# Eight-core attention and low-rank FFN block: order of the output projection, four x1 row buffers, order of loads and stores in the first projection

## The chip, the cores and the metric

The kernel runs on the 8 cores of one Trainium2 chip. The cores do not talk to each other. Each of the 4 sequences belongs to two cores, and each of these computes every second row of the result (2048 rows). The metric is the device time of the slowest core in microseconds.

## The reference

One post-norm transformer layer over data of 4 x 4096 x 1024 float32, with causal attention of 16 heads of 64 and a feed-forward network whose two weight matrices are each a product through rank 256.

```python
x = _layernorm(x + _L0_attn_ref(x, qkv_w, qkv_b, out_w, out_b), axis=-1)
x = _layernorm(x + _L0_ffn_ref(x, U1, V1, b1, U2, V2, b2), axis=-1)
# attention: softmax(q k^T / 8, causal) v, heads joined, times out_w^T, plus out_b
# ffn: P = x U1; H = gelu(P V1 + b1); Q = H U2; Q V2 + b2
```

## The kernel before, in words

It is written engine by engine; every engine has its own list of work, and semaphores tie them together. Every float32 factor is held as two bfloat16 parts, high and low, and each product is three matmuls (`mm3`, lines 393 to 395).

**First projection.** Heads are handled in 8 pairs. For the first pair, `project(0)` runs alone. The input comes in 8 blocks of 512 columns. SP loads each block in two halves (`load_x32`, 2 MB of float32 in all), ScalarE makes the high part (line 920), VectorE the low part (line 654), SP stores both parts to a scratch in memory (line 292, 2 MB) for the later pairs, and TensorE makes keys, queries and values of the block. `x_high(t + 2)` on ScalarE waits until block t + 2 is loaded and block t is stored, because the two share a buffer. On ScalarE it stands ahead of the eviction of the keys of block t + 1, which TensorE's value products of that block need. Three weight tiles of the second pair (`load_w(1, k)`, 512 KB each) are loaded on the same queue of SP.

**Attention.** 80 steps a pair, each with `scores`, an exponential on ScalarE, a low part on VectorE, and `values` for the step two before. Between scores and values TensorE takes some units of a side job, `pulls(i)` of them. For the first seven pairs this is the projection of the next pair.

**Output projection.** In the eighth pair the side job is `outproj`. It goes over 4 row groups g of 512 rows. B is a small product that spreads the softmax sums. O(g, w) for w from 0 to 3 is the output projection of 128 rows, two halves k of 8 units of 3 matmuls; a unit ends at each `yield`. VectorE adds the residual (line 782) and takes statistics, GpSimd makes the factors (lines 1100 to 1111), ScalarE normalises (line 982), VectorE makes the low part of the normalised rows, x1l (line 791), and T(g, w), two units of 8 small matmuls (lines 542 and 543), transposes it. ScalarE and VectorE evict T into x1T. P(g) is 16 units that multiply x1T of the group with U1. The order is `A_ORDER`, row 0 to 3 with each T one row behind its O, except T(g, 3), which stands right behind T(g, 2), and then P(g). The part of the attention output that O(g) reads, `asb`, has a single buffer of 1792 KB, and SP loads it for group g + 1 (line 330) once O(g, 3) has ended. Group 3 stands in the feed-forward stage.

**Feed-forward stage.** 128 turns m, 32 for a row group: `hidden` (6 matmuls), gelu on ScalarE (line 1030), some units of the side job, `down` for the turn two before (6 matmuls). Its weights lie in four quarters. Quarter q is first read at turn 8q. The quarters 1 to 3 are loaded on SP's queue once `v_att` has come to 32 (line 327), ahead of the store of x1 for row tile 12. `pass_x1` stores a finished x1 row tile, waits for it to land and loads the next residual rows into `xo`. From the second group on the side job is Y, the last product of the group before, to which VectorE adds the x1 rows loaded back from memory (line 377), two buffers of `xo` taking turns.

Of the kernel before, what the change touches and what calls it, by code (L numbers as in the profile page):

```python
# [13 lines left out]
DM = 1024  # L14
T = 4096
# [16 lines left out]
def _tile_order():  # L32

    order = []
    for p in range(NP):
        for t in range(NB):
            order.append(("K", p, t))
            n = spread_in(p, t)
            if n is not None:
                order.append(("B", n))  # L40
            order += [("Q", p, t), ("V", p, t)]
        order += [("M", p, k) for k in range(3)]
    order.append(("B", 27))
    for g in range(G):
        order.append(("B", 28 + g))
        for kind, w in A_ORDER:
# [15 lines left out]
A_ORDER = (("O", 0), ("O", 1), ("T", 0), ("O", 2), ("T", 1), ("O", 3), ("T", 2), ("T", 3), ("P", 0))  # L62
# [22 lines left out]
def pulls(i):  # L85
# [9 lines left out]
    return 267 * (r - 11) // 68 - 267 * (r - 12) // 68  # L95


def ffn_pulls(m):

    if m < FC:  # L100
        return 3
    return 1 if m % FC >= 5 and m % 3 == 0 else 0


def _build():
# [108 lines left out]
    z = z_flat.rearrange("p (a n) -> p a n", n=DM)  # L214
    zh = z_flat.bitcast(BF16).rearrange("p (a n two) -> p a n two", n=DM, two=2)[:, :, :, 1]
# [28 lines left out]
    d_x1s = [sem("d_x1s0"), sem("d_x1s1")]  # L244
    d_yw = [sem("d_y0"), sem("d_y1"), sem("d_y2")]
# [22 lines left out]
    def sync_program(e):  # L268
# [90 lines left out]
        for g in range(G):  # L359
            if g > 0:  # L360
                e.wait_ge(t_tile, TILE["O", g - 1, 3, 1] + 1)
                if g == 3:
                    e.wait_ge(d_st[1], 16 * 14)
                load_asb(g)
            if g == 3:
# [5 lines left out]
            for w in range(4):  # L371
                pass_x1(4 * g + w)
# [18 lines left out]
    def tensor_program(e):  # L391
# [123 lines left out]
        def outproj():  # L515
            spread(27)
            yield
            for g in range(G):
                spread(28 + g)
                yield  # L520
                e.wait_ge(d_wo, 16)
                e.wait_ge(d_asb, 16 * (g + 1))
                for kind, w in A_ORDER:
                    cols = slice(128 * w, 128 * w + 128)
                    for k in range(2):
                        bank = tile((kind, g, w, k))
                        if kind == "O":
                            half = slice(512 * k, 512 * k + 512)
                            for ch in range(CC):
                                s = asb[:, ch] if ch < 7 else ath[g % 2]  # L530
                                if ch == 7:
                                    e.wait_ge(v_att, 29 + g)
                                last = mm3(bank, s[:, 0, cols], s[:, 1, cols], wo[:, ch, 0, half], wo[:, ch, 1, half],
                                           ch == 0, ch == CC - 1)
                                if ch == CC - 1:
                                    last.then_inc(t_tile, 1)
                                yield
                        elif kind == "T":
                            e.wait_ge(v_x1l, 4 * g + w + 1)
                            for j in range(4):  # L540
                                out, src = bank[:, 128 * j:128 * j + 128], slice(512 * k + 128 * j, 512 * k + 128 * j + 128)
                                e.matmul(out, zh[:, (4 * g + w) % 3, src], ident16, start=True, stop=False)
                                last = e.matmul(out, x1l[:, src], ident16, start=False, stop=True)
                            last.then_inc(t_tile, 1)
                            yield
                        else:
                            e.wait_ge(v_ev, TILE["T", g, 3, 1] + 1)
                            e.wait_ge(d_u1, 16)
                            rank = slice(128 * k, 128 * k + 128)
                            for ch in range(CC):  # L550
                                last = mm3(bank, u1[:, ch // 4, 0, ch % 4, rank], u1[:, ch // 4, 1, ch % 4, rank],
                                           x1T[:, 0, ch], x1T[:, 1, ch], ch == 0, ch == CC - 1)
                                if ch == CC - 1:
                                    last.then_inc(t_tile, 1)
                                yield
# [79 lines left out]
    def vector_program(e):  # L635
# [141 lines left out]
        def add_rows(name, ti, k):  # L777
# [4 lines left out]
            e.tensor_tensor(half, bank_of(name), xo[:, ti % 2, 512 * k:512 * k + 512], ALU.add).then_inc(v_ev, 1)  # L782
# [10 lines left out]
        def outproj():  # L793
# [3 lines left out]
            for g in range(G):  # L797
                norm = normalise(28 + g)
                next(norm, None)
                yield  # L800
                for kind, w in A_ORDER:
                    ti, cols = 4 * g + w, slice(128 * w, 128 * w + 128)
                    for k in range(2):
                        name = (kind, g, w, k)
                        if kind == "O":
                            for ch in range(CC):
                                next(norm, None)
                                if ch == 5 and k == 0 and w > 0:
                                    x1_low(ti - 1)
                                if ch == CC - 1:  # L810
                                    e.wait_ge(p_xo, ti + 1)
                                    if ti >= 3 and k == 0:
                                        e.wait_ge(p_x1, ti - 2)
                                        e.wait_ge(t_tile, TILE["T", (ti - 3) // 4, (ti - 3) % 4, 1] + 1)
                                    add_rows(name, ti, k)
                                    if k == 1:
                                        statistics(ti)
                                yield
                        elif kind == "T":
                            if w == 3 and k == 0:  # L820
                                x1_low(ti)
                            e.wait_ge(a_hi, HIGH[name] + 1)
                            e.tensor_tensor(x1T[:, 1, 4 * k:4 * k + 4, cols],  # L823
                                            bank_of(name).rearrange("p (a n) -> p a n", a=4),
                                            x1T[:, 0, 4 * k:4 * k + 4, cols], ALU.subtract).then_inc(v_ev, 1)
                            yield
                        else:
                            for ch in range(CC):
                                if ch == CC - 1:
                                    e.wait_ge(a_hi, HIGH[name] + 1)  # L830
                                    e.tensor_tensor(pt[:, g, 1, k], bank_of(name), pt[:, g, 0, k],
                                                    ALU.subtract).then_inc(v_ev, 1)
                                yield

        def last_product(g):
            for w in range(4):
                k16 = 4 * g + w
                ti = 16 + k16
                for dk in range(2):
                    if dk == 0:  # L840
                        e.wait_ge(d_xow[k16 % 2], 16 * (8 + k16 // 2 + 1))
# [5 lines left out]
                    add_rows(("Y", g, w, dk), ti, dk)  # L847
# [57 lines left out]
    def scalar_program(e):  # L905
# [79 lines left out]
        def outproj():  # L985
            yield
            for g in range(G):
                yield
                for kind, w in A_ORDER:
                    ti, cols = 4 * g + w, slice(128 * w, 128 * w + 128)  # L990
                    for k in range(2):
                        name = (kind, g, w, k)
                        if kind == "O":
                            for ch in range(CC):
                                if ch == 3 and k == 0 and w > 0:
                                    normalise(ti - 1)
                                yield
                        elif kind == "T":
# [209 lines left out]
```

## Time and profile before

| | us |
|---|---|
| median of 3 runs | 2820.14 (2752.41, 2820.14, 2857.9) |
| profiled execution, its own time | 2754.0 |
| its span, slowest core | 2752.4 |
| spans of the cores | 2743.6 to 2752.4 |
| TensorE busy | 2635.8 (96%) |
| VectorE, ScalarE, GpSimd busy | 1395.1, 973.2, 166.5 |
| granted clock, mean over the core | 0.981 |

Busy time is the union of an engine's instructions. The granted clock is TensorE's, 1.00 being 2.4 GHz and 0.50 being 1.2 GHz. The first pair's projection ends at about 144 us of the span, the eighth pair's attention runs from about 1918 to 2282 us, and the feed-forward stage follows.

### The profile page before, as it was taken

What the parts mean: (1) busy time and instruction counts of PE and PEld (TensorE: products, weight loads), DVE (VectorE), ACT (ScalarE), POOL (GpSimd) and SP (SyncE); (2) the same over time, 40 slices, a digit from 0 to 9 for tenths busy, and PEclk for the clock granted to TensorE, in tenths of its full rate; (3) what the DMA queues carried; (4) which work ended last, traced back from release to release, by engine and by line L of the source; (5) the groups of instructions that cost most, each with busy time, mean ns of one, the idle gap of its engine ahead of it and who ended that gap; (6) DMA issues with size and microseconds to landing.
All of it is one profiled execution on the core that took longest, in us unless ns stands there. A gap on an engine that the chain in (4) does not pass through costs nothing.

```text
span 2752.4 us, 57190 instructions; the slowest of 8 cores (2743.6 to 2752.4 us)
## 1 busy us (share of the span) xinstructions
PE 2635.8 (96%) x23184; PEld 1278.6 (46%) x23184; DVE 1395.1 (51%) x1801; ACT 973.2 (35%) x1142; POOL 166.5 (6%) x254
## 2 busy tenths in 40 slices
PE   5999999999999999999999999999989889899997
PEld 4754445444444544454444444544333334344443
DVE  3545546555564655455555645554655454333333
ACT  3334333343343343343433433333323232222222
POOL 0000000000000000000000000000222231101101
PEclk9999999999999999999999999999989999999999
DMA  9823222223223233222232222231411123101112
GB/s 280 283 105 109 96 101 85 82 87 114 97 82 104 78 101 116 100 85 82 82 112 105 82 81 78 94 112 45 167 66 47 43 79 117 62 10 52 46 47 77
DMA packets 44750, 260.66 MB, mean 95 GB/s; under 512 B 4816, under 2 KB 4816, under 8 KB 34256
## 3 DMA queue, kind: packets, MB, share of 16 engines
q1 hardware_dynamic: 44496, 257.00, 27.0%
q8 instruction: 193, 3.16, 0.5%
q14 instruction: 61, 0.50, 0.1%
HBM read 201.40 MB, written 55.57 MB: 93 GB/s over the span
## 4 chain that ended last, share of the span: by engine, by line
PE 92%; DVE 3%; issue 2%; DMA 1%; ACT 1%; POOL 1%; SPq 0%; DVEq 0%; POOLq 0%; ACTq 0%
PE pb L393 19%; PE pb L395 17%; PE pb L394 17%; PE pb L484 15%; PE pb L504 11%; PE pb L511 7%; PE pb L508 4%; PE pb L488 1%; DMA arena<-x_blk 1%; PE pb L411 0%; DVE arena L752 0%; DVE arena L782 0%; DVE arena L823 0%; PE pb L406 0%; DVE bnst L784 0%
## 5 line engine op out<-in xcount | busy, mean ns | idle before, releaser
L393 PE MATMUL pb<-arena 128*128 128x128 bf16 (+2 forms) x3968 | 1044.4, 287 | 51.0 <-DVE arena L654 17.7
L970 ACT ACTIVATE arena<-pb,mneg 128x1024 f32<-128x1024 f32 (+7 forms) x640 | 617.0, 964 | 1216.0 <-PE pb L484 728.5
L394 PE MATMUL pb<-arena 128*128 128x128 bf16 (+2 forms) x3968 | 1039.4, 285 | 0.0
L395 PE MATMUL pb<-arena 128*128 128x128 bf16 (+2 forms) x3968 | 1039.0, 285 | 0.0
L752 DVE TENSOR_TENSOR arena<-arena 128x1024 bf16<-128x1024 f32 (+7 forms) x640 | 667.3, 1047 | 405.1 <-ACT arena L970 404.7
L393 PEld LDWEIGHTS pb<-arena 128*128 128x128 bf16 x3968 | 388.5, 98 | 343.9 <-issue 202.4
L395 PEld LDWEIGHTS pb<-arena 128*128 128x128 bf16 x3968 | 388.7, 98 | 182.6 <-issue 7.2
L484 PE MATMUL pb<-arena 64*128 64x512 bf16 (+7 forms) x3840 | 460.3, 346 | 0.0
L394 PEld LDWEIGHTS pb<-arena 128*128 128x128 bf16 x3968 | 389.4, 98 | 141.2 <-issue 4.5
L504 PE MATMUL pb<-arena 128*64 128x512 bf16 (+7 forms) x2560 | 362.7, 362 | 3.6 <-DVE arena L759 2.2
L511 PE MATMUL pb<-arena,ones 128*32 128x512 bf16 (+7 forms) x2560 | 238.7, 360 | 0.0
L508 PE MATMUL pb<-arena 128*64 128x512 bf16 (+7 forms) x1280 | 221.7, 343 | 4.1 <-DVE arena L752 4.1
L484 PEld LDWEIGHTS pb<-arena 64*128 64x128 bf16 x3840 | 132.2, 95 | 185.9 <-issue 117.8
L1030 ACT ACTIVATE arena<-pb,b1s 128x512 f32<-128x512 f32 x128 | 87.9, 687 | 309.6 <-PE pb L395 309.6
L504 PEld LDWEIGHTS pb<-arena 128*64 128x64 bf16 x2560 | 91.0, 108 | 178.1 <-issue 154.1
L511 PEld LDWEIGHTS pb<-arena,ones 128*32 128x32 bf16 x2560 | 65.9, 93 | 222.6 <-issue 214.6
L854 DVE TENSOR_TENSOR arena<-arena 128x512 bf16<-128x512 f32 x128 | 89.3, 698 | 144.5 <-ACT arena L1030 144.5
L730 DVE TENSOR_TENSOR arena<-pb,arena 128x512 bf16<-128x512 f32 x64 | 44.2, 691 | 202.4 <-ACT arena L956 202.4
L697 DVE SCALAR_TENSOR_TENSOR arena<-pb,qkvb,arena 128x512 bf16<-128x512 f32 x64 | 48.0, 750 | 167.0 <-ACT arena L931 167.0
L1088 POOL TENSOR_SCALAR mrow<-mrow 1x2 f32<-1x2 f32 x8 | 2.8, 350 | 1903.6 <-DVE mrow L742 1903.6
L782 DVE TENSOR_TENSOR arena<-pb,arena 128x512 f32<-128x512 f32 x64 | 44.1, 688 | 142.9 <-PE pb L395 135.7
L664 DVE RECIPROCAL arena<-pb 128x128 f32<-128x128 f32 x128 | 113.4, 923 | 1.2 <-PE pb L407 1.1
(78 smaller groups left out, 1236.5 us busy)
## 6 DMA issues: line engine op xcount, KB each, us to landing
arena<-x_scr SPq DMA_DIRECT2D x56, 2048.0 KB, 9.1
arena<-x_blk SPq DMA_DIRECT2D x16, 1024.0 KB, 16.7
x_scr<-arena SPq DMA_DIRECT2D x8, 2048.0 KB, 11.1
arena<-w_post SPq DMA_DIRECT2D x28, 512.0 KB, 6.1
w_scr<-arena SPq DMA_DIRECT2D x28, 512.0 KB, 2.9
arena<-qkv_wP SPq DMA_DIRECT2D x24, 512.0 KB, 12.2
arena<-x_own SPq DMA_DIRECT2D x16, 512.0 KB, 3.4
arena<-w_scr SPq DMA_DIRECT2D x4, 2048.0 KB, 18.1
```

The costliest lines, as they stand in the source:

```text
L393: e.matmul(out, lh, rh, start=start, stop=False)
L394: e.matmul(out, lh, rl, start=False, stop=False)
L395: return e.matmul(out, ll, rh, start=False, stop=stop)
L484: last = e.matmul(pb[2 * par + h][:, o:512], kk[hp, keys], qq[hp, rows], start=k == 0, stop=k == 2 and not diag)
L504: e.matmul(pb[4][hp, o:512], vk[:, cc, hp], ph[:, h, o:512], start=st, stop=False)
L508: e.matmul(pb[4][hp, o:512], kv.vh[:, cc, hp], pl[:, h, o:512], start=False, stop=end)
L511: last = e.matmul(pb[5][32 * k:32 * k + 32, o:512], ones16[:, 0:32], part[:, o:512], start=first, stop=end)
L664: last = e.reciprocal(rinv[:, cols], bank[:, cols])
L752: e.tensor_tensor(plo[:, i % 3, :, o:512], at[:, i % 3, :, o:512], phi[:, i % 3, :, o:512], ALU.subtract).then_inc(v_lo, 1)
L854: e.tensor_tensor(htl[:, m % 3], gel[:, m % 3], geh[:, m % 3], ALU.subtract).then_inc(v_hl, 1)
L970: e.activation(out=at[:, i % 3, :, o:512], in_=ps[:, 2 * par:2 * par + 2, o:512], func=AF.Exp, bias=mneg[:, p:p + 1], scale=0.125).then_in ...
L1030: e.activation(out=gel[:, m % 3], in_=pb[m % 2], func=AF.Gelu_apprx_tanh, bias=b1s[:, m % FC:m % FC + 1], scale=1.0).then_inc(a_gel, 1)
```

## The change

`A_ORDER` is replaced by `OUT_ORDER`, a list over all four groups. T(g, 3) and P(g) now stand behind O(g + 1, 0), and behind a filler of 8 empty units for the last group. The pulls of the eighth pair go from 267 to 231, and those of turns 0 to 23 of the feed-forward stage from 3 to 4, so that the groups 2 and 3 move partly and further into that stage. SP issues the load of `asb` for the next group ahead of the store of row tile 3, 7 or 11, and the weight quarters behind the store of row tile 11. The x1 rows for Y come into four buffers in the place of x1T, each loaded ahead of the store that is four tiles behind it. In the first projection, the load of block t + 2 stands ahead of the store of block t, and the weights of the second pair are spread over the first three blocks.

```diff
-A_ORDER = (("O", 0), ("O", 1), ("T", 0), ("O", 2), ("T", 1), ("O", 3), ("T", 2), ("T", 3), ("P", 0))
+OUT_ORDER = []
+for _g in range(G):
+    OUT_ORDER += [("B", _g, 0), ("O", _g, 0)]
+    if _g > 0:
+        OUT_ORDER += [("T", _g - 1, 3), ("P", _g - 1, 0)]
+    OUT_ORDER += [("O", _g, 1), ("T", _g, 0), ("O", _g, 2), ("T", _g, 1), ("O", _g, 3), ("T", _g, 2)]
+OUT_ORDER += [("-", 3, 0), ("T", 3, 3), ("P", 3, 0)]
...
-    return 267 * (r - 11) // 68 - 267 * (r - 12) // 68
+    return 231 * (r - 11) // 68 - 231 * (r - 12) // 68
...
-        return 3
+        return 4 if m < 24 else 3
...
+    xr = x1T.rearrange("p s a n -> p (s a n)").bitcast(F32).rearrange("p (a n) -> p a n", n=DM)
...
-        e.wait_ge(v_w, 3)
-        for k in range(3):
-            load_w(1, k)
         for t in range(NB):
             e.wait_ge(v_x, 2 * t + 2)
-            e.dma_start(out=d_xhl[t], in_=xb[t % 2].rearrange("p s a n -> p (s a n)")).then_inc(d_xst[t % 2], 16)
             if t + 2 < NB:
                 load_x32(t + 2)
+            e.dma_start(out=d_xhl[t], in_=xb[t % 2].rearrange("p s a n -> p (s a n)")).then_inc(d_xst[t % 2], 16)
+            if t < 3:
+                e.wait_ge(v_w, 3)
+                load_w(1, t)
...
+        for ti in range(16):
+            if ti in (3, 7, 11):
+                e.wait_ge(t_tile, TILE["O", ti // 4, 3, 1] + 1)
+                if ti == 11:
                     e.wait_ge(d_st[1], 16 * 14)
-                load_asb(g)
-            if g == 3:
+                load_asb(ti // 4 + 1)
+            if ti == 12:
...
                 e.wait_ge(v_att, 32)
                 e.wait_ge(t_av, ALL)
                 for q in range(1, 4):
                     load_post(quarter[q].rearrange("p (a n) -> p a n", n=2048), 12 + 4 * q, 4, d_q[q])
-            for w in range(4):
-                pass_x1(4 * g + w)
+            pass_x1(ti)
...
-            e.dma_start(out=xo[:, k % 2, :], in_=d_x1[128 * k:128 * k + 128, :]).then_inc(d_xow[k % 2], 16)
+            e.dma_start(out=xr[:, k % 4, :], in_=d_x1[128 * k:128 * k + 128, :]).then_inc(d_xr[k % 4], 16)
 
         for k in range(2):
             e.wait_ge(d_x1s[k], 16 * 8)
+        e.wait_ge(t_tile, TILE["P", 3, 0, 1] + 1)
+        for k in range(4):
             load_x1(k)
         for k in range(16):
+            if k + 4 < 16:
+                e.wait_ge(v_ev, TILE["Y", k // 4, k % 4, 1] + 1)
+                load_x1(k + 4)
             e.wait_ge(a_ln, 17 + k)
             e.dma_start(out=d_y[128 * k:128 * k + 128, :], in_=z[:, (16 + k) % 3, :]).then_inc(d_yw[k % 3], 16)
-            if k + 2 < 16:
-                e.wait_ge(v_ev, TILE["Y", k // 4, k % 4, 1] + 1)
-                load_x1(k + 2)
...
```

The three `outproj` generators of TensorE, VectorE and ScalarE walk this list in the same way. On ScalarE the normalisation of a row tile stands at the fourth unit of the next O (`ch == 3`, now also for w = 0), on VectorE its low part at the sixth (`ch == 5`), and for row tile 15 both stand in the filler.

The first place is SP's queue at the change from group 0 to group 1 in the eighth pair. L354 and L365 store x1 row tiles, L334 and L345 load residual rows, L330 and L341 load `asb`. Before:

```order
181 L354 DMA x_scr<-arena 128x1024 [waits p_x1]
182 L334 DMA arena<-x_own 128x1024 [waits d_x1s0]
183 L354 DMA x_scr<-arena 128x1024 [waits p_x1]
184 L334 DMA arena<-x_own 128x1024 [waits d_x1s1]
185 L330 DMA arena<-att_scr 128x7x1024 [waits t_tile]
186 L354 DMA x_scr<-arena 128x1024 [waits p_x1]
```

Of the change:

```order
188 L365 DMA x_scr<-arena 128x1024 [waits p_x1]
189 L345 DMA arena<-x_own 128x1024 [waits d_x1s0]
190 L341 DMA arena<-att_scr 128x7x1024 [waits t_tile]
191 L365 DMA x_scr<-arena 128x1024 [waits p_x1]
192 L345 DMA arena<-x_own 128x1024 [waits d_x1s1]
```

The load of `asb` has moved ahead of the store and load of row tile 3.

The second place is TensorE at the same change of groups, from the last T matmuls of row 2 to the first O of group 1 (only in the changed program do these lie side by side). L516 to L523 are `values`, L496 `scores`, L418 and L419 are B, L405 to L407 the first unit of O(1, 0).

```order
14095 L556 MATMUL pb<-ident,arena 128x128
14096 L555 MATMUL pb<-ident,arena 128x128
14097 L556 MATMUL pb<-ident,arena 128x128
14098 L516 MATMUL pb<-arena 64x512 [waits a_exp]
14099 L516 MATMUL pb<-arena 64x512 x3
14100 L520 MATMUL pb<-arena 64x512 [waits v_lo]
14101 L520 MATMUL pb<-arena 64x512
14102 L523 MATMUL pb<-arena,ones 32x512 x4
14103 L496 MATMUL pb<-arena 128x512 [waits a_exp]
14104 L496 MATMUL pb<-arena 128x512 x5
14105 L418 MATMUL pb<-arena,sel 128x512 [waits v_ev,v_den]
14107 L405 MATMUL pb<-arena 128x512 [waits d_wo,d_asb,v_ev]
```

Between the end of O(0, 3) and the unit that waits for `d_asb` there are now T(0, 2), one values, one scores and B; before, T(0, 3) and the 16 units of P(0) stood there as well.

The third place is the start of SP's queue. Before:

```order
9 L273 DMA arena<-qkv_wP 128x1024 [waits v_w]
10 L273 DMA arena<-qkv_wP 128x1024 x2
11 L292 DMA x_scr<-arena 128x8192 [waits v_x]
12 L278 DMA arena<-x_blk 128x2048 x2
13 L292 DMA x_scr<-arena 128x8192 [waits v_x]
```

Of the change:

```order
9 L289 DMA arena<-x_blk 128x2048 [waits v_x]
10 L289 DMA arena<-x_blk 128x2048
11 L302 DMA x_scr<-arena 128x8192
12 L284 DMA arena<-qkv_wP 128x1024 [waits v_w]
13 L289 DMA arena<-x_blk 128x2048 [waits v_x]
```

Block 2 is now loaded first, and one weight tile instead of three stands ahead of block 3.

## Rows read from the trace of the kernel before

**Rows 1.** Page: span, busy time, and bytes moved in 40 equal slices
```profile
span 2752.4 us, 57190 instructions; the slowest of 8 cores (2743.6 to 2752.4 us)
PE 2635.8 (96%) x23184; PEld 1278.6 (46%) x23184; DVE 1395.1 (51%) x1801; ACT 973.2 (35%) x1142; POOL 166.5 (6%) x254
GB/s 280 283 105 109 96 101 85 82 87 114 97 82 104 78 101 116 100 85 82 82 112 105 82 81 78 94 112 45 167 66 47 43 79 117 62 10 52 46 47 77
```
**Rows 2.** Waits of TensorE: total us, times, longest
```profile
PE pb L542 <- DVE arena L791: 30.5, 4, 9.0
PE pb L393 <- DVE arena L697: 10.4, 2, 7.4
PE pb L542 <- DVE arena L782: 2.8, 4, 1.0
```
**Rows 3.** Windows of 10 us: busy time by engine, granted clock, DMA share, GB/s
```profile
2030.00:2040.00 10.00, 3.42 (x21) 2.09 (x23) 7.21 (x7) 2.55 (x4) 2.52 (x2) 0.50 0.44 141
2040.00:2050.00 10.00, 10.00 (x56) 3.31 (x52) 1.23 (x1) 2.60 (x3) 1.70 (x1) 0.88 0.39 149
...
2260.00:2270.00 10.00, 8.72 (x68) 4.46 (x69) 3.94 (x5) 2.41 (x4) 1.42 (x2) 0.79 0.64 197
```
**Rows 4.** DMA issues at 2035, 2148 and 1919 us: KB, us to landing
```profile
arena<-att_scr SPq DMA_DIRECT2D x1, 1792.0 KB, 9.6
...
arena<-att_scr SPq DMA_DIRECT2D x1, 1792.0 KB, 9.2
...
arena<-att_scr SPq DMA_DIRECT2D x1, 1792.0 KB, 23.8
```
**Rows 5.** Timeline of TensorE: one attention step, and one T unit
```profile
2182.94 0.64 PE L504 MATMUL pb<-arena 128*64 128x512 bf16 x4
...
2184.07 0.82 PE L484 MATMUL pb<-arena 64*128 64x512 bf16 x6
...
2187.52 0.64 PE L504 MATMUL pb<-arena 128*64 128x512 bf16 x4
...
2097.32 0.22 PE L542 MATMUL pb<-ident,arena 128*128 128x128 bf16 x1
...
2097.71 0.22 PE L543 MATMUL pb<-ident,arena 128*128 128x128 bf16 x1
```
**Rows 6.** Timeline of ScalarE: gelu of two turns with three units each
```profile
2295.00 0.69 ACT L1030 ACTIVATE arena<-pb,b1s 128x512 f32<-128x512 f32 x1 [3.94 <-PE pb L395]
2299.57 0.69 ACT L1030 ACTIVATE arena<-pb,b1s 128x512 f32<-128x512 f32 x1 [3.88 <-PE pb L395]
```
**Rows 7.** Quarter loads (first two, then all), and GpSimd and SP behind a normalisation
```profile
arena<-w_scr SPq DMA_DIRECT2D x2, 2048.0 KB, 12.6
arena<-w_scr SPq DMA_DIRECT2D x3, 2048.0 KB, 15.8
...
2312.24 2.35 POOL L1124 TENSOR_TENSOR arena<-arena 128x1024 f32<-128x1024 f32 x1 [1.48 <-ACT arena L982]
...
2314.67 0.33 SPq L354 DMA_DIRECT2D x_scr<-arena  x1
2317.35 0.35 SPq L334 DMA_DIRECT2D arena<-x_own  x1
```
**Rows 8.** Timeline of the last 25 us: ScalarE, SP, VectorE
```profile
2730.33 1.24 ACT L982 ACTIVATE arena<-arena,lnst 128x1024 f32<-128x1024 f32 x1 [8.93 <-POOL lnst L1111]
...
2732.07 0.39 SPq L377 DMA_DIRECT2D arena<-x_scr  x1
...
2737.96 0.69 DVE L782 TENSOR_TENSOR arena<-pb,arena 128x512 f32<-128x512 f32 x1 [7.19 <-DMA arena<-x_scr]
```
**Rows 9.** Timeline of the first 50 us: SP and ScalarE
```profile
23.38 1.28 SPq L273 DMA_DIRECT2D arena<-qkv_wP  x3
...
25.48 1.54 SPq L278 DMA_DIRECT2D arena<-x_blk  x2
...
48.26 1.91 ACT L920 ACTIVATE arena<-arena 128x2048 bf16<-128x2048 f32 x1 [2.65 <-DMA arena<-x_blk]
```

More of the change, by code:

```diff
@@ L43, in _tile_order @@
     order.append(("B", 27))
-    for g in range(G):
-        order.append(("B", 28 + g))
-        for kind, w in A_ORDER:
+    for kind, g, w in OUT_ORDER:
+        if kind == "B":
+            order.append(("B", 28 + g))
+        elif kind != "-":
             order += [(kind, g, w, k) for k in range(2)]
@@ L244, in _build @@
     d_x1s = [sem("d_x1s0"), sem("d_x1s1")]
+    d_xr = [sem("d_xr0"), sem("d_xr1"), sem("d_xr2"), sem("d_xr3")]
     d_yw = [sem("d_y0"), sem("d_y1"), sem("d_y2")]
@@ L517, in outproj @@
             yield
[L518 to L525, printed above, removed]
-                        bank = tile((kind, g, w, k))
[L527 to L544, printed above, removed]
-                            yield
[L546 to L555, printed above, removed]
@@ new lines, in outproj @@
+            for kind, g, w in OUT_ORDER:
+                cols = slice(128 * w, 128 * w + 128)
+                if kind == "B":
+                    spread(28 + g)
+                    yield
+                    e.wait_ge(d_wo, 16)
+                    e.wait_ge(d_asb, 16 * (g + 1))
+                    continue
+                for k in range(2):
+                    if kind == "O":
+                        bank, half = tile((kind, g, w, k)), slice(512 * k, 512 * k + 512)
+                        for ch in range(CC):
+                            s = asb[:, ch] if ch < 7 else ath[g % 2]
+                            if ch == 7:
+                                e.wait_ge(v_att, 29 + g)
+                            last = mm3(bank, s[:, 0, cols], s[:, 1, cols], wo[:, ch, 0, half], wo[:, ch, 1, half],
+                                       ch == 0, ch == CC - 1)
+                            if ch == CC - 1:
+                                last.then_inc(t_tile, 1)
+                            yield
+                    elif kind == "T":
+                        bank = tile((kind, g, w, k))
+                        e.wait_ge(v_x1l, 4 * g + w + 1)
+                        for j in range(4):
+                            out, src = bank[:, 128 * j:128 * j + 128], slice(512 * k + 128 * j, 512 * k + 128 * j + 128)
+                            e.matmul(out, zh[:, (4 * g + w) % 3, src], ident16, start=True, stop=False)
+                            last = e.matmul(out, x1l[:, src], ident16, start=False, stop=True)
+                        last.then_inc(t_tile, 1)
+                        yield
+                    elif kind == "P":
+                        bank = tile((kind, g, w, k))
+                        e.wait_ge(v_ev, TILE["T", g, 3, 1] + 1)
+                        e.wait_ge(d_u1, 16)
+                        rank = slice(128 * k, 128 * k + 128)
+                        for ch in range(CC):
+                            last = mm3(bank, u1[:, ch // 4, 0, ch % 4, rank], u1[:, ch // 4, 1, ch % 4, rank],
+                                       x1T[:, 0, ch], x1T[:, 1, ch], ch == 0, ch == CC - 1)
+                            if ch == CC - 1:
+                                last.then_inc(t_tile, 1)
+                            yield
+                    else:
+                        for _ in range(4):
+                            yield
@@ L775, in statistics, with add_rows @@
             e.bn_aggr(lnst[:, ti % 2, 0:2], bnst[:, ti % 2]).then_inc(v_st, 1)
-        def add_rows(name, ti, k):
+        def add_rows(name, ti, k, rows):
             nonlocal n_own
@@ L781, in add_rows @@
             e.wait_ge(t_tile, TILE[name] + 1)
-            e.tensor_tensor(half, bank_of(name), xo[:, ti % 2, 512 * k:512 * k + 512], ALU.add).then_inc(v_ev, 1)
+            e.tensor_tensor(half, bank_of(name), rows[:, 512 * k:512 * k + 512], ALU.add).then_inc(v_ev, 1)
             e.wait_ge(v_ev, TILE[name] + 1)
@@ L796, in outproj @@
             yield
[L797 to L825, printed above, removed]
-                            yield
[L827 to L833, printed above, removed]
@@ L840, in last_product @@
                     if dk == 0:
-                        e.wait_ge(d_xow[k16 % 2], 16 * (8 + k16 // 2 + 1))
+                        e.wait_ge(d_xr[k16 % 4], 16 * (k16 // 4 + 1))
                         if k16 < 3:
@@ L846, in last_product @@
                             e.wait_ge(d_yw[k16 % 3], 16 * (k16 // 3))
-                    add_rows(("Y", g, w, dk), ti, dk)
+                    add_rows(("Y", g, w, dk), ti, dk, xr[:, k16 % 4])
                     if dk == 1:
```

103 lines of the change are left out of this document (72 added, 31 removed).

## The prediction

> **What bounds the kernel now.** The page comes first: TensorE is busy for 96% of the span and no other engine for more than 51% [rows 1], so only what lengthens or shortens TensorE's list, or its waits, moves the end. The matmuls are the same in number before and after, so the sum goes over waits. Second come the waits of TensorE. The largest is the T products' wait for VectorE's line 791, the low part of the normalised rows: 30.5 us in four waits, the longest 9.0, one for each row group [rows 2]. The next is a wait of value products for the eviction of the keys, of which one of 7.4 us stands in the first projection [rows 2]. Third come the windows around such waits, since a stopped TensorE is also a slower one afterwards. Fourth come the timelines of the end and of the start, and of what now stands between O(g, 3) and O(g + 1, 0). The profiled execution took 2754.0 us, span 2752.4. That is 66 us under the median of 2820.14; of the three runs the lowest is 2752.41. The sum is made against 2754.0 and holds for an execution of that kind.
>
> **The waits of T(g, 3).** Ahead of T(g, 3) now stand B and the 16 units of O(g + 1, 0). A turn of the feed-forward stage with 3 units holds 21 matmuls and takes 2299.57 - 2295.00 = 4.57 us [rows 6], so a matmul is 0.218 us and a unit 0.65. Sixteen units are 10.4 us, more than the longest wait, and the attention steps between them add to it. For the last group the filler leaves four pairs of down and hidden, 12 matmuls or 2.6 us each, less about 0.4 us by which I find the chain later than TensorE. Gain 30.5 - 0.4 = 30.1. The T products move behind an O and then wait for its eviction; such waits are 2.8 us in four [rows 2], so three more cost about 2.
>
> **The clock behind them.** In the window at 2030 TensorE's clock is granted at 0.50 throughout while it works for 3.42 us, and in the next at 0.88, which is 2.4 us at 0.50 [rows 3]: 5.8 us of work at 1.2 instead of 2.4 GHz, a loss of 2.9. At 2260 it is 0.79 over 10 us, 4.2 at half, of which 1.3 idle: a loss of 1.5 [rows 3]. With the mean, 2.2, four stops cost 8.8, and that is gained.
>
> **A new wait: `asb`.** It has one buffer. SP may load group g + 1 only when O(g, 3) has ended, and O(g + 1, 0) now comes much sooner. What is left to cover the load is T(g, 2), the fixed part of a step, and B. A T unit of 8 matmuls is 2097.71 - 2097.32 + 0.06 = 0.45 us [rows 5], two of them 0.9. A step with 4 units takes 2187.52 - 2182.94 = 4.58 us [rows 5], less 4 x 0.65 leaves 1.97 for values and scores. B is two matmuls, 0.44. The cover is 3.3 us. The load landed 9.6 and 9.2 us after its issue [rows 4], with a load of 512 KB just ahead of it, a load that is not there now; as 1.8 MB took about 9.4 with it, I put the load alone at 7.8, its share of the bytes (7.8 against 2.2) behind some latency. With 0.2 for SP's wake, TensorE stops for 7.8 + 0.2 - 3.3 = 4.7 us, at the change from group 0 to 1 and from 1 to 2. From 2 to 3 the change lies in the feed-forward stage: the cover is 12 matmuls, two T units and B, 3.95 us, and the wait 4.1. Sum 13.5. A stop of this length lies between none and those of rows 3, so its clock costs 0 to 2.9; I take 1.5, the shorter of the two, three times: 4.5. Together 18. Bounds: 9.6 without a discount and 2.9 of clock give 27.6; a load that the cover hides gives 0. Queued behind the waiting matmul are all later scores and values, so nothing else of TensorE's work fills it; ScalarE and VectorE only follow.
>
> The Trainium skill, "DMA: Bandwidth & Descriptors", section "Anatomy of one DMA", fits a copy on the GpSimd path as about 2 us plus its bytes over 436 GB/s, an estimate of 6.2 us here. By that the three waits would be 3.1, 3.1 and 2.5, and the total about 5 us lower. The trace does not agree with it for these loads on SP's queue: 9.2 and 9.6 [rows 4].
>
> **A new wait: quarter 1.** The quarters are now issued behind the store of row tile 11, the last of O(2, 3), which ends in turn 3. From that end, TensorE passes the `asb` wait and one unit at 8.7 us, and reaches hidden of turn 8 after three turns of 5.2 and one down: 25.6. The quarter's way: gelu of turn 5 ends at 12.0, since the normalisation stands behind it on ScalarE; normalisation 1.24 [rows 8], GpSimd's sum 2.35 [rows 7], done at 15.8; the store until it has landed 2317.35 - 2314.67 = 2.7 [rows 7], a load of residual rows, and the quarters are issued at 19.0. Two of them landed at a median of 12.6, three at 15.8 [rows 7]: the second took 15.8, so the first 9.4. It is there at 28.4, a wait of 2.8, with clock 4.5. Bounds: 0, if anything on this way is 3 us faster, and 8, if the load of residual rows and the first quarter share the queue. Before, the same load was issued in turn 2 and hidden.
>
> **The end.** VectorE waits 7.19 us for x1 rows [rows 8]. Their load is issued at 2732.07 [rows 8], behind the store of a result, which waits for the normalisation at 2730.33 [rows 8]. With four buffers this load goes out at the eviction of Y four tiles earlier, and the wait goes. What is late next is the z buffer of the last tile, free once the store that is issued at the end of that normalisation (2730.33 + 1.24) has landed, some 2.7 us later as in rows 7; by then the last tile's rows are just being added. Gain 7, bounds 4 and 8.
>
> **The start.** The second half of block 2 came at 48.26 after a wait [rows 9], and it holds back, in ScalarE's order, the evicting of the keys of block 1, for which TensorE stands 7.4 us [rows 2]. Ahead of it went three weight loads, 1.57 MB from 23.38 [rows 9]; at 283 GB/s [rows 1] they are 5.5 us. But `x_high(2)` also needs the store of block 0, now behind the load, so the two halves come together, and one high part of 1.91 us [rows 9] that lay under the transfer no longer does. 5.5 - 1.9 = 3.6, and the queue starts a little sooner: 4. Bounds 0 (the same bytes must pass before each block) and 7.
>
> **Costs nothing.** The pulls only move units between stages in which TensorE is the bound. A step with 3.4 units still takes 1.97 + 3.4 x 0.65 = 4.2 us, and ScalarE and VectorE are busy for 35% and 51% of the span [rows 1]. SP's wait for P(3) ahead of the x1 loads ends about five turns before Y begins.
>
> Sum: 30.1 + 8.8 + 7 + 4 - 2 - 18 - 4.5 = 25.4 saved, 2754.0 - 25.4 = **2728.6 us**.
>
> **The rivals.** A, the new waits are hidden: `asb` and quarter 1 land in time. Then 22.5 more is saved, 2706. For it: outside the projection the queue is nearly empty. Against: no load of this size landed under 9 us [rows 4] and the cover is 3.3.
>
> B, the new waits are as bad as the old: 27.6 for `asb`, 8 for quarter 1, nothing at the start. 2728.6 + 9.6 + 3.5 + 4 = 2745.7. For it: the rows of 9.2 and 9.6 as they stand. The Trainium skill, "TensorE: Matmul & The Clock Gate", section "HAM oscillation", tells of a kernel whose wait for a transfer in every tile pays the clock's fall each time; it speaks for B, and rows 3 agree for waits of 7 to 9 us.
>
> C, the load of `asb` is slow, and the kernel slower than before. It landed 23.8 us after its issue where others stood ahead of it in the queue [rows 4]. With that the three waits are 20.7, 20.7 and 20.1, with 2.9 of clock each 70 us: 2728.6 + 52 = 2781. It decides from a landing of 7.8 + 25.4 / 3 = 16.3 us on. Against: at its new place only a store of 512 KB may stand ahead.
>
> D, T(g, 3) still waits: the chain from O(g, 3) is late as ScalarE and VectorE do not reach it before the fourth and sixth unit of an O that itself starts late. If half of the 38.9 stays, 2748. Against: the other T products have the same order and hardly wait.
>
> **Numbers.** The forecast 0.56 (own range 2716 to 2741), A 0.14, B 0.20, C 0.04, D 0.06. The range goes from 2704, just under A, to 2753, over B and D with some of the start lost as well; that leaves out C and the outer part of A, and of mixed cases. Two per cent, about what a measurement can tell from no change, is 55 us, under 2699 or over 2809. Faster 0.06, the part of A in which the clock too gives more; slower 0.02, C with later loads behind it; same 0.92.
>
> **What would show it.** Waits of L555 for VectorE's x1l near zero, three new waits of L405 for a DMA from `att_scr`, 4 to 5 us each, and one for `w_scr` of about 3 in turn 8. Clock under 1.00 behind them. The last rows' wait for `x_scr` gone, and the gap of L405 around 46 us down to some 3. I am wrong if the `asb` waits are under 2 us or over 8, or if the first projection ends over 7 us earlier.

## The result and the profile after

The changed kernel took 0.9954 of the time of the kernel before (95% interval 0.9936 to 0.9972), some 12.7 us less, with a lowest of 2736.6 us against 2750.8 and a profiled execution of 2742.5. By the interval that is 7.7 to 17.6 us. The forecast was 25.4 us less, and the measured gain is half of that. (Both kernels also had executions some 70 to 410 us longer, in which the cores of one die or of both run at a lower clock; they are left out of the ratio and explain nothing here.)

The page of the slowest core after, and the waits of TensorE there (line, what it waited for, total us, times, longest):

```profile
span 2741.0 us, 57191 instructions; the slowest of 8 cores (2722.5 to 2741.0 us)
PE 2636.6 (96%) x23184; PEld 1275.7 (47%) x23184; DVE 1402.9 (51%) x1801; ACT 975.2 (36%) x1142; POOL 165.4 (6%) x254
...
PE pb L405 <- DVE arena L714: 14.3, 5, 4.4
PE pb L405 <- DMA arena<-att_scr: 12.7, 3, 6.3
PE pb L405 <- DVE arena L840: 12.1, 8, 2.4
...
PE pb L555 <- DVE arena L799: 5.0, 7, 1.4
PE pb L405 <- DMA arena<-w_scr: 4.5, 1, 4.5
...
PE pb L555 <- DVE arena L808: 0.5, 1, 0.5
```

L405 to L407 are now the three matmuls of a product, L555 the transposition T, L799 and L808 VectorE's lines for the residual and for x1l, and L840 its line for the eviction of T. L808 is what L791 was: the 30.5 us of [rows 2] are 0.5. In their place stand three waits for `asb` (`att_scr`), 12.7 us, and one for a weight quarter (`w_scr`), 4.5. The matmuls' wait for the eviction of keys, L697 in [rows 2], is L714 now and has not shrunk: it was 10.4 us in two, of which 7.4 in one, and is 14.3 in five.

The spans are the second thing to see. Before, the cores lay within 9 us of each other; after, within 18.5, from core 4 with 2722.5 us to core 7 with 2741.0. This is no accident of one execution: over the executions behind the ratios the slowest core lies 4.3 us above the mean of the eight with the kernel before (sixteen executions) and 8.1 us with the change (five).

**Where each core's time lies.** The start of the one-column matmul that ends a pair's projection (L468 before, L480 after) marks two places in every core's trace, the end of the first pair's projection and the end of the seventh pair's side job. The third stretch, up to the core's end, holds the eighth pair with the output projection, and the feed-forward stage. Mean of the eight cores in us, and the least and the greatest core in brackets:

| run | first projection | pairs | third stretch | span |
|---|---|---|---|---|
| before | 146.1 (144.2 to 148.0) | 1768.5 | 833.7 (832.3 to 836.3) | 2748.2 (2743.6 to 2752.4) |
| change | 148.1 (144.8 to 151.9) | 1766.8 | 813.9 (808.8 to 819.6) | 2728.8 (2722.5 to 2741.0) |
| start_back | 146.6 (139.8 to 149.8) | 1768.3 | 815.5 (811.6 to 819.2) | 2730.3 (2725.7 to 2736.8) |
| start_only | 147.1 (145.5 to 148.3) | 1766.7 | 832.3 (831.7 to 834.1) | 2746.0 (2743.0 to 2748.2) |
| w_spread | 147.2 (143.2 to 152.2) | 1767.0 | 814.7 (810.4 to 818.5) | 2728.8 (2721.3 to 2736.5) |
| closing_only | 146.8 (143.5 to 149.8) | 1767.6 | 825.8 (824.6 to 827.1) | 2740.2 (2736.8 to 2747.0) |
| quarters | 145.5 | 1767.6 | 812.1 (809.1 to 815.8) | 2725.2 (2719.3 to 2730.3) |
| ring | 145.5 | 1767.5 | 800.7 (798.8 to 803.1) | 2713.7 (2708.4 to 2716.7) |
| ring_quarters | 146.0 | 1769.2 | 795.5 (793.9 to 799.3) | 2710.7 (2704.0 to 2715.6) |

The change took 19.4 us from the mean core and 11.4 from the slowest. The third stretch became 19.8 us shorter in the mean, against 21.4 by the prediction's terms for it; the first projection became no shorter. The table is made from one execution of each kernel, and a difference of 1 to 2 us in the first two columns is taken here as no more than the runs differ by.

### The profile page after: what moved, and what is told of

It reads as the page before. It is cut to its first block, busy times and chain, and to the rows that moved or that the text cites. A ratio compares the mean times of both kernels' runs of the same rounds, so it can differ in the third digit from the quotient of the medians.

```text
span 2741.0 us, 57191 instructions; the slowest of 8 cores (2722.5 to 2741.0 us)
## 1 busy us (share of the span) xinstructions
PE 2636.6 (96%) x23184; PEld 1275.7 (47%) x23184; DVE 1402.9 (51%) x1801; ACT 975.2 (36%) x1142; POOL 165.4 (6%) x254
## 4 chain that ended last, share of the span: by engine, by line
PE 90%; DMA 4%; DVE 3%; issue 2%; ACT 1%; POOL 1%; SPq 0%; DVEq 0%; POOLq 0%; ACTq 0%
PE pb L405 18%; PE pb L407 16%; PE pb L406 16%; PE pb L496 15%; PE pb L516 11%; PE pb L523 7%; PE pb L520 4%; DMA x_scr<-arena 2%; PE pb L500 1%; DMA arena<-att_scr 1%; DMA arena<-x_blk 0%; PE pb L423 0%; DMA arena<-w_scr 0%; DVE arena L769 0%; PE pb L418 0%
## 5 line engine op out<-in xcount | busy, mean ns | idle before, releaser
L405 PE MATMUL pb<-arena 128*128 128x128 bf16 (+2 forms) x3968 | 1044.9, 287 | 66.2 <-DVE arena L671 17.1
L407 PE MATMUL pb<-arena 128*128 128x128 bf16 (+2 forms) x3968 | 1039.4, 285 | 0.0
L405 PEld LDWEIGHTS pb<-arena 128*128 128x128 bf16 x3968 | 388.6, 98 | 360.9 <-issue 220.6
L407 PEld LDWEIGHTS pb<-arena 128*128 128x128 bf16 x3968 | 389.0, 98 | 182.9 <-issue 7.6
L496 PE MATMUL pb<-arena 64*128 64x512 bf16 (+7 forms) x3840 | 461.1, 346 | 0.0
L516 PE MATMUL pb<-arena 128*64 128x512 bf16 (+7 forms) x2560 | 362.8, 363 | 2.8 <-DVE arena L776 1.9
L523 PE MATMUL pb<-arena,ones 128*32 128x512 bf16 (+7 forms) x2560 | 239.0, 360 | 0.0
L496 PEld LDWEIGHTS pb<-arena 64*128 64x128 bf16 x3840 | 132.3, 95 | 186.9 <-issue 119.2
L516 PEld LDWEIGHTS pb<-arena 128*64 128x64 bf16 x2560 | 91.0, 108 | 177.3 <-issue 153.5
L523 PEld LDWEIGHTS pb<-arena,ones 128*32 128x32 bf16 x2560 | 65.9, 93 | 222.8 <-issue 214.6
L714 DVE SCALAR_TENSOR_TENSOR arena<-pb,qkvb,arena 128x512 bf16<-128x512 f32 x64 | 48.0, 750 | 166.9 <-ACT arena L953 166.9
L799 DVE TENSOR_TENSOR arena<-pb,arena 128x512 f32<-128x512 f32 x64 | 44.1, 689 | 125.8 <-PE pb L407 125.1
```

Of the source, the lines that this page charges most:

```text
L405: e.matmul(out, lh, rh, start=start, stop=False)
L407: return e.matmul(out, ll, rh, start=False, stop=stop)
L496: last = e.matmul(pb[2 * par + h][:, o:512], kk[hp, keys], qq[hp, rows], start=k == 0, stop=k == 2 and not diag)
L516: e.matmul(pb[4][hp, o:512], vk[:, cc, hp], ph[:, h, o:512], start=st, stop=False)
L523: last = e.matmul(pb[5][32 * k:32 * k + 32, o:512], ones16[:, 0:32], part[:, o:512], start=first, stop=end)
```

## The experiments

Edits are against the changed kernel, if not said otherwise.

### The start of SP's queue

Theory S: the new order of store and load harms. Rival R: it doesn't matter. start_back brings the old start back:

```diff
+        e.wait_ge(v_w, 3)
+        for k in range(3):
+            load_w(1, k)
         for t in range(NB):
             e.wait_ge(v_x, 2 * t + 2)
-            if t + 2 < NB:
-                load_x32(t + 2)
             e.dma_start(out=d_xhl[t], in_=...).then_inc(d_xst[t % 2], 16)
-            if t < 3:
-                e.wait_ge(v_w, 3)
-                load_w(1, t)
+            if t + 2 < NB:
+                load_x32(t + 2)
```

> The changed kernel with the start of SP's queue as before: three weight tiles first, then for each block the store ahead of the load. Theory S (stores): the first projection got longer because each store of a block, now behind the load of the block after next, lands last, and ScalarE may not overwrite its buffer before. Then this run ends the first projection at 146 us (mean of the cores) instead of 148, no core at 152, ScalarE waits for no x_scr store, and the time is 2 to 5 us under the changed kernel's: ratio to the kernel before 0.994 to 0.992. Theory R (the start is not the cause, cores only differ from run to run): the ratio stays at 0.9954, and the end of the first projection scatters as before.

start_only is the kernel before with the new start alone, the same lines the other way round.

> The kernel before with nothing but the new start of SP's queue. Theory S: the first projection ends 2 us later in the mean of the cores (148 against 146) and up to 4 on the slowest, ratio 1.0005 to 1.0015, waits of ScalarE for x_scr stores about 10 us in four. The prediction's reading: 4 us earlier, ratio 0.9985.

w_spread puts the store ahead of the load again and keeps the weights spread:

```diff
-            if t + 2 < NB:
-                load_x32(t + 2)
             e.dma_start(out=d_xhl[t], in_=...).then_inc(d_xst[t % 2], 16)
+            if t + 2 < NB:
+                load_x32(t + 2)
             if t < 3:
                 e.wait_ge(v_w, 3)
                 load_w(1, t)
```

> The changed kernel with each block's store ahead of the load again, but the three weight tiles spread over the first three blocks as in the change. It tells the two halves of the new start apart. Theory S: only the order of store and load did harm; the weights out of the way bring block 2 some 3 us earlier, so the first projection ends at 143 to 144 us and the ratio is 0.992 to 0.991. Theory W (the spread weight tiles stand in front of later blocks and do the harm): it ends at 148 as in the changed kernel, ratio 0.995.

Measured, as ratios to the kernel before: start_back 0.9948 (0.9929 to 0.9967), start_only 0.9999 (0.9989 to 1.0008), w_spread 0.9949 (0.9936 to 0.9962), against 0.9954 for the change. Theory S in its strong form (0.992 to 0.991 for w_spread) lies outside that run's interval. The new start alone costs at most some 2 us (the interval of start_only ends at 1.0008), and taking it back gains nothing certain. The prediction's reading, a gain of 4 us or 0.9985 for start_only, lies outside that run's interval too. The end of the first projection scatters over the cores by 3 to 10 us with every start. Yet what ScalarE waits for did change as theory S said. Its waits in the first projection, of the kernel before (core 4), of the change (core 7) and of w_spread:

```profile
ACT arena L920 <- DMA arena<-x_blk: 10.7, 4, 5.2
...
ACT arena L942 <- DMA x_scr<-arena: 10.3, 4, 3.9
ACT arena L942 <- DMA arena<-x_blk: 3.5, 2, 2.4
...
ACT arena L942 <- DMA arena<-x_blk: 14.0, 8, 2.7
```

In the first row it waits for the load of a block, which stood last in the queue; in the next two it waits for the store, which stands last now; in the fourth for the load again. The sum is 10.7, 13.8 and 14.0 us on these three cores. Over all cores it is 8.1 to 13.0 before, 8.7 to 13.9 with the change and 7.1 to 15.5 in w_spread. The wait follows whichever transfer is behind the other, and no effect of the order on its size shows above the scatter of the cores.

That left the question of what its size follows. half_store_new and half_store_old, one execution each, halve the bytes of the stores with the new and the old start. The other halves are stored behind the last block:

```diff
-            e.dma_start(out=d_xhl[t], in_=xb[t % 2].rearrange("p s a n -> p (s a n)")).then_inc(d_xst[t % 2], 16)
+            e.dma_start(out=d_xhl[t, :, 0:CC * 512], in_=xb[t % 2][:, 0].rearrange("p a n -> p (a n)")).then_inc(d_xst[t % 2], 16)
```

> The changed kernel with only the high part of each block stored in the first projection (1 MB in place of 2), and eight stores of 1 MB with contents that are not x's low parts after it, so the output is not the reference's; only the end of the first projection is read. Theory Q (the queue's bytes bound the first projection, in whatever order they stand): with 8 MB less ahead, it ends at 139 to 142 us in the mean of the cores in place of 148, and ScalarE's waits for x_scr (5 to 10 us by core) go. Theory O (it is the order: the store behind the load): the store still lands after the load, and the end stays above 146.

> The same halved stores with the start of before, stores ahead of loads. Theory Q: also 139 to 142 us, within 1 us of the other run, so the order is worth nothing once the bytes are fewer. Theory O: 3 us or more earlier than half_store_new.

The first projection ended at 137.1 us in the mean with the new start (135.6 to 138.3) and at 139.1 with the old (137.0 to 142.4), 11.0 and 7.5 us earlier than with whole stores (the change and start_back). On the slowest core of half_store_new ScalarE's waits for transfers are down to

```profile
ACT arena L947 <- DMA arena<-x_blk: 3.8, 2, 2.6
```

and no row for `x_scr` is left. So the bytes set the waits (theory Q); with the new start the gain is even 2 us larger than its range of 139 to 142 allowed. Whether the limit is the core's own queue or the memory that all cores use is not shown. The order has a value of 2 us in this one pair of executions, for loads first, where theory Q had at most 1. For the kernel this is no gain: the stores put off come back in the pairs, which are 11 to 13 us longer (1779.8 and 1779.6 in the mean).

### The closing rows

closing_only is the kernel before with the four x1 buffers:

```diff
-            e.dma_start(out=xo[:, k % 2, :], in_=d_x1[128 * k:128 * k + 128, :]).then_inc(d_xow[k % 2], 16)
+            e.dma_start(out=xr[:, k % 4, :], in_=d_x1[128 * k:128 * k + 128, :]).then_inc(d_xr[k % 4], 16)
```

> The kernel before with nothing but the four x1 buffers for the closing rows and their loads ahead of the stores. By the prediction's step the wait of VectorE for x_scr (7.2 us) goes and 7 us are saved, ratio 0.9975. Rival: the last store of a result that frees the z buffer takes its place, and only 4 us are saved, ratio 0.9985.

0.9979 (0.9969 to 0.9990), about 5.8 us for the slowest core, and the third stretch is 7.9 us shorter in the mean of the cores. The prediction had 7. The interval holds the rival's 0.9985 as well; what speaks against the rival is the stretch, and that on no core more than 0.4 us is left of VectorE's wait, which was 5.5 to 7.7 us. VectorE's wait for the x1 rows, 7.19 us in [rows 8], has a small successor in the changed kernel, the one that the prediction named, for the store that frees the last z buffer:

```profile
2730.55 0.69 DVE L799 TENSOR_TENSOR arena<-pb,arena 128x512 f32<-128x512 f32 x1 [0.40 <-DMA y_own<-arena]
```

### The two new waits

quarters is start_back with the weight quarters issued before the store of row tile 11:

```diff
-            if ti == 12:
+            if ti == 11:
                 e.wait_ge(v_att, 32)
                 e.wait_ge(t_av, ALL)
```

> The changed kernel with the start of before, and with the weight quarters 1 to 3 issued behind the load of asb and ahead of the store of row tile 11, where v_att has come to 32 some 8 us earlier than that store. Theory: TensorE's wait for w_scr at turn 8 (1.8 to 4.8 us by core) goes to nothing, and with it the fall of the clock behind it on the cores that have one; the stage behind the seventh pair, 815.5 us in the mean of the cores with the start of before, becomes 811, the slowest core gains more than the mean, ratio 0.9948 becomes 0.993. Rival: the load of asb and the quarters, now one right behind the other, share the queue, the wait for asb grows by what the other loses, and the ratio stays.

0.9922 (0.9908 to 0.9937). The interval overlaps that of start_back, so the trace has to carry the reading. No core waits for `w_scr` any more; it was 2.1 to 5.5 us in start_back. The waits for `att_scr` are 11.7 to 15.0 us by core, against 9.0 to 14.3 in start_back (on the core with 9.0 a third wait, of 6.1 us at the same place, is put down to VectorE), so the rival's exchange is small, if there is one. The third stretch is 3.4 us shorter in the mean, and the slowest core lies 5.6 us above the mean of the eight over five executions, where it was 7.7 over three in start_back.

ring is start_back with `asb` as a ring of 9 chunks; group g's chunk c lies in slot (7g + c) % 9, and each part has semaphores of its own:

```diff
-    asb = c.take(2 * 7 * 512).rearrange("p (a s n) -> p a s n", s=2, n=512)
+    asb = c.take(2 * 9 * 512).rearrange("p (a s n) -> p a s n", s=2, n=512)
...
+PARTS = ((0, 2), (2, 4), (4, 7))
...
-                load_asb(ti // 4 + 1)
+                for part in (1, 2):
+                    load_asb(ti // 4 + 1, *PARTS[part], part)
+                if ti < 11:
+                    load_asb(ti // 4 + 2, *PARTS[0], 0)
...
-                            s = asb[:, ch] if ch < 7 else ath[g % 2]
+                            s = asb[:, (7 * g + ch) % 9] if ch < 7 else ath[g % 2]
```

> The changed kernel with the start of before, and asb as a ring of 9 chunks in place of 7: the first two chunks of the next group are loaded a group ahead, the others in two loads, waited for at units 2 and 4. Theory: the three waits for att_scr (7 to 15 us by core) and the clock falls behind them go; the stage is 800 to 804 us in the mean of the cores instead of 815.5, the ratio 0.990. Rival: the waits only move two to four units on, as the load of chunks 2 and 3 still lands 5 us after the end of O(g, 3), and half of the 12 us stays: 808, ratio 0.9925.

0.9884 (0.9866 to 0.9901), and 800.7 us for the third stretch, 14.8 less than start_back; the theory's 800 to 804. One core waits 0.2 us for `att_scr`, the others not at all. Every core still waits for `w_scr`, 2.0 to 5.7 us.

> Both edits, the ring of 9 chunks and the earlier quarters, with the start of before. Theory: their gains add up, as they lie at different places: the stage at 796 to 800 us in the mean, the spread between the cores' stages back to 4 us as in the kernel before (832.3 to 836.3) from the changed kernel's 11 (808.8 to 819.6), since no transfer is waited for any more; ratio 0.988. Rival: the spread between the cores stays at about 10 us, as it has another origin than waits for transfers; ratio 0.991.

0.9867 (0.9849 to 0.9884), 795.5 us, 20.0 less than start_back, and the least ratio of all kernels here: 2716.8 us beside 2753.2 for the kernel before on the same chip, as the medians of the executions that the ratio uses. The two gains add up (14.8 + 3.4 = 18.2 alone). The spread of the stretch over the cores is 5.4 us, where the theory had 4 and the rival 10; it was 7.6 in start_back and 10.8 in the change. Its slowest core:

```profile
PE pb L417 <- DVE arena L855: 8.5, 6, 1.9
PE pb L418 <- DVE arena L855: 5.9, 3, 2.6
PE pb L570 <- DVE arena L814: 5.0, 7, 1.4
...
PE pb L417 <- DMA arena<-w_scr: 1.0, 1, 1.0
```

L855 is the eviction of T, L814 that of O. These waits were there before and are what is left, beside a rest of 1.0 us for a quarter. That for the eviction of T has grown, though: from 11.5 us in the mean of the cores before (there L823) to 13.8 with the change and 15.7 here, a price that the prediction did not name.

> Both edits with the weight tiles spread over the first three blocks, stores ahead of loads. The spread start was no different from the other two in the run w_spread (0.9949), so the theory expects the same as ring_quarters within 0.1%, 0.988; the end of the first projection is expected to scatter between 140 and 152 us over the cores as it did in every run, with any of the starts.

0.9878 (0.9857 to 0.9899), with 794.9 us for the third stretch: no difference from ring_quarters, as expected.

## Why the prediction was wrong, step by step

**The waits of T(g, 3): right.** 30.5 us became 0.4 to 0.5 on every core, the 0.4 in the place named, behind the filler. The T products' waits for the eviction of O went from 2.8 us in four to 5.0 in seven, where 2 more was said.

**The new waits for `asb`: right in place and sum, with the single sizes off.** On the slowest core they are 4.05, 6.25 and 2.43 us, together 12.7; said were 4.7, 4.7 and 4.1, together 13.5. At the third, B had already stood 1.5 us for the eviction of T, a wait that the sum did not have and that the load now covers. The loads landed 7.8, 9.3 and 7.6 us after their issue on that core (said 7.8), and this row is one of them:

```profile
arena<-att_scr SPq DMA_DIRECT2D x1, 1792.0 KB, 7.8
```

The estimate of 6.2 us by the fit of the Trainium skill, "DMA: Bandwidth & Descriptors", section "Anatomy of one DMA", is under all of these. The price, clock with it, came out as 14.8 us when ring took it away, where 18 was said.

**The wait for quarter 1: right.** Said 2.8 at turn 8, measured 1.8 to 4.8 by core; taking it away gave 3.4 and, on top of the ring, 5.2 us, where 4.5 was said.

**The end: right.** 7 said, 7.9 in the mean of the cores, some 5.8 in the time of the slowest.

**The third stretch as a sum.** In the mean of the cores, TensorE's waits from 1921 us on fell from 63.2 to 45.1 us, by 18.1; the prediction's terms for them give 30.1 + 7 - 2 - 13.5 - 2.8 = 18.8. The rest of the 19.8 us, 1.7, is what the clock gave; its terms are 8.8 - 4.5 - 1.7 = 2.6. In ring_quarters, where next to nothing is left of the new waits, the waits fell by 31.8 us and the stretch by 38.2, so the clock gave 6.4 there, where 8.8 was said. Up to here the mechanism holds.

**The start: wrong.** This is the step "Ahead of it went three weight loads, 1.57 MB ... 5.5 - 1.9 = 3.6 ... 4". It took the bytes from in front of one block and did not follow them to the next. The same step's own lower bound said it: "the same bytes must pass before each block". The queue is busy through the whole stage (280 and 283 GB/s in the first two slices of 68.8 us in [rows 1], 273 and 272 after). TensorE's waits for the eviction of keys that the high part of a block holds up, first of block 2 before (core 4), then of the blocks 2 to 5 after (core 7):

```profile
53.48 0.26 PE L393 MATMUL pb<-arena 128*128 128x128 bf16 x1 [7.41 <-DVE arena L697]
...
48.80 0.22 PE L405 MATMUL pb<-arena 128*128 128x128 bf16 x1 [1.84 <-DVE arena L714]
...
66.31 0.26 PE L405 MATMUL pb<-arena 128*128 128x128 bf16 x1 [3.76 <-DVE arena L714]
...
82.64 0.22 PE L405 MATMUL pb<-arena 128*128 128x128 bf16 x1 [1.26 <-DVE arena L714]
...
99.39 0.22 PE L405 MATMUL pb<-arena 128*128 128x128 bf16 x1 [3.00 <-DVE arena L714]
```

At block 2 the step came true: 7.4 us became 1.8. But what is not waited for there is waited for at the blocks 3 to 5, 8.0 us together, where no wait stood before. In start_only, which changes nothing else, all waits for the eviction of keys in the first projection sum to 8.1 to 12.2 us by core, before to 7.7 to 13.0. The gain was 0; on the slowest cores of the profiled executions the first projection even ended at 151.9 against 147.9.

**From one core to the slowest: left out.** Each term came from one core and was put against the slowest core's time. That holds while the waits are between engines of a core: before, the third stretch was within 4 us on all cores, and the wait for line 791 was 30.5 or 30.6 us on each. Now TensorE waits for transfers, and their time differs by core. The wait for the quarter is 1.8 to 2.3 us on four cores of the change, whose third stretch is 808.8 to 811.2 us, and 4.5 to 4.8 on the other four, with 815.6 to 819.6. The clock makes more of it. Windows of 5 us around the quarter's wait, first of core 4 (2722.5 us), then of core 7 (2741.0); the column behind the busy times is the granted clock:

```profile
2280.00:2285.00 5.00, 3.33 (x16) 1.26 (x13) 2.42 (x1) 0.25 (x1) 2.23 (x1) 1.00 1.01 410
2285.00:2290.00 5.00, 4.44 (x27) 2.31 (x28) 0.83 (x2) 1.18 (x2) 0.00 (x0) 1.00 1.03 355
...
2295.00:2300.00 5.00, 0.83 (x4) 0.19 (x2) 0.00 (x0) 0.00 (x0) 0.75 (x1) 0.80 0.96 356
2300.00:2305.00 5.00, 4.72 (x12) 1.75 (x13) 0.00 (x0) 0.69 (x1) 0.00 (x0) 0.51 1.03 418
```

Core 4 stopped for 2.2 us and kept 2.4 GHz; core 7 stopped for 4.5, fell to 1.2 GHz and worked so for the next 4.7 us, a loss of another 2.3. All four cores with the long wait fell so, and none of the other four. The length of the stop does not decide it alone, though. In start_back, core 0 stopped for 2.2 us at the same place, behind the same unbroken matmuls, and fell:

```profile
2285.00:2290.00 5.00, 4.38 (x13) 1.66 (x14) 0.00 (x0) 0.69 (x1) 0.00 (x0) 0.66 1.07 397
```

The clock's deficit, (1 - clock) summed over the windows from 1925 us to the end, is 28.5 to 31.8 us on the cores before and 14.7 to 23.4 after, and the cores with 22.8, 21.3 and 23.4 are the three with the longest third stretch (817.8, 818.4 and 819.6; the others have 808.8 to 815.6). With nearly all transfer waits gone, in ring_quarters, it is 8.9 to 12.7. In start_back the split is not so clean: core 3 waited 2.3 us for the quarter and has 819.0 us. So that the waits for transfers, with the clock behind them, make the spread is borne out by the change, quarters and ring_quarters, and not shown for each core.

The error sums as follows. Forecast 25.4, measured on the slowest profiled cores 11.4, a difference of 14.0. The first projection gives 8.0 of it (4.0 longer in place of 4 shorter), the third stretch 7.0 (14.4 saved in place of 21.4), and the pairs between, untouched by the change, -1.1. In the mean of the cores the third stretch is only 1.6 short. In the change's profiled execution one core, 7, has both the latest first projection and the longest third stretch; that the two meet on one core is not shown to be more than chance. Over all executions behind the ratios, the greater distance of the slowest core from the mean costs 3.8 us (8.1 against 4.3). With the 4 of the start and the 1.6 of the third stretch this makes 9.4 of the 12.7 us that are missing; the rest is within the interval and stays open.

**The rivals.** Of A, the hidden loads, nothing came by itself; ring_quarters all but met its condition by another buffer plan and took 2717.2 us in its profiled execution, where A had 2706. B was the nearest in time (2745.7), but not for its reasons: the waits were no worse than the old ones, and only its "nothing at the start" holds. C and D did not happen.

**Left open.** Why the end of the first projection differs by up to 10 us between the cores of one execution, and between executions on one core, was not settled: eight cores load and store at the same time, and no run had fewer cores. Why a stop of 2.2 us keeps the clock once and loses it another time was not followed up either. Whether the remaining scatter of the third stretch in ring_quarters comes from the 0.9 to 2.1 us that four cores still wait for `w_scr` was not tried.

## What to carry to other kernels

When a step moves ahead of the work that gave a single buffer time to be filled, work out what is left between the last reader and the first new one before counting the gain: here 3.3 us of cover against a load of 7.6 to 9.3 took back 14.8 us, and a ring with two more chunks returned them. Reordering transfers in a queue that is full moves the wait and not its size; count the bytes up to each point of need, or take bytes away. And where a wait between a core's engines turns into a wait for memory, price the slowest core and not the typical one.

## What the runs showed of the hardware

Behind the same unbroken run of matmuls, a stop of TensorE of 2.2 us left the clock at 2.4 GHz on one core (the change, core 4) and took it to 1.2 GHz on another (start_back, core 0, where the next eight matmuls ran at the slow pace); stops of 4.5 to 4.8 us took it down on all four cores that had one, with 2.3 us lost on core 7. And a load of 1792 KB with nothing beside it on the core's own queue landed after 7.6 to 9.3 us, a scatter of 1.7 us for which the core's own trace shows no cause.
